# Scores in quarter tiles around the attention products, and the swapped half of v moved by GpSimd instead of DMA

**Trace summary.** The page is one execution under the profiler, slowest core; times in us unless marked ns, Lnnn a source line. Parts: engine busy times, 40 slices in busy tenths (PEclk is TensorE's granted clock), DMA queues, the critical chain, the costliest instruction groups (busy, mean ns, idle before and its releaser), DMA issues.

```text
span 923.9 us, 35614 instructions
## 1 busy us (share of the span) xinstructions
PE 906.3 (98%) x12568; PEld 816.6 (88%) x12568; DVE 672.6 (73%) x1155; ACT 724.5 (78%) x1413; POOL 474.8 (51%) x518
## 2 busy tenths in 40 slices
PE   8799999999999999999999999999999999999996
PEld 7799989998998998999899898899989989899995
DVE  4477777777767777777777777777777777777764
ACT  5578878887887887788788788778878878887885
POOL 4355554554555555455455545545555554554551
PEclk9899999999999999999999999999999999999998
DMA  9798988988998898888889889889889988988835
GB/s 146 142 194 186 197 182 194 186 181 190 191 186 182 194 185 181 193 187 183 188 192 185 183 194 186 181 192 189 184 185 193 185 182 193 187 181 191 185 105 149
DMA packets 703128, 168.42 MB, mean 182 GB/s; under 512 B 538752, under 2 KB 703104, under 8 KB 703104
## 3 DMA queue, kind: packets, MB, share of 16 engines
q1 hardware_dynamic: 701616, 167.76, 86.5%
q10 hardware_dynamic: 1488, 0.33, 0.2%
HBM read 67.37 MB, written 67.11 MB: 146 GB/s over the span
## 4 chain that ended last, share of the span: by engine, by line
PE 96%; SPq 3%; DMA 1%; ACT 0%; issue 0%; DVE 0%
PE s_ps L252 15%; PE att_ps L269 14%; PE prod L234 13%; PE prod L239 13%; PE prod L235 13%; PE t_ps L221 9%; PE t_ps L223 6%; PE t_ps L222 6%; PE pt_ps L280 6%; SPq L154 2%; DMA v_swapped<-ev 1%; SPq L160 0%; SPq L171 0%; ACT y_out L356 0%; DVE y_pre L434 0%
## 5 line engine op out<-in xcount | busy, mean ns | idle before, releaser
L475 POOL TENSOR_TENSOR xt_lo<-xt,xt_hi 128x512 fp32r<-128x512 f32 x255 | 327.7, 1285 | 364.8 <-ACT xt_hi L331 364.8
L239 PE MATMUL prod<-w_hi,xt_lo 128*128 128x256 f32 x1024 | 288.8, 282 | 4.7 <-DMA v_swapped<-ev 4.7
L337 ACT COPY t_sb<-t_ps 128x512 f32<-128x512 f32 x256 | 150.4, 587 | 178.9 <-PE t_ps L223 178.9
L234 PE MATMUL prod<-w_hi,xt_hi 128*128 128x256 f32 x1024 | 289.4, 283 | 0.0
L235 PE MATMUL prod<-w_lo,xt_hi 128*128 128x256 f32 x1024 | 288.5, 282 | 0.0
L343 ACT COPY ev<-prod 128x512 f32<-128x512 f32 x512 | 275.7, 594 | 6.0 <-PE prod L239 5.5
L405 DVE TENSOR_REDUCE row_max<-s_ps 128x8 f32<-128x512 f32 x128 | 88.5, 692 | 217.5 <-PE s_ps L252 217.5
L234 PEld LDWEIGHTS prod<-w_hi,xt_hi 128*128 128x128 f32 x1024 | 193.8, 189 | 23.0 <-ACT ev L343 0.4
L235 PEld LDWEIGHTS prod<-w_lo,xt_hi 128*128 128x128 f32 x1024 | 194.0, 189 | 6.3
L239 PEld LDWEIGHTS prod<-w_hi,xt_lo 128*128 128x128 f32 x1024 | 194.5, 190 | 4.9 <-issue 4.9
L482 POOL TENSOR_TENSOR p_norm<-probs,row_inv 128x256 f32<-128x256 f32 x256 | 151.5, 612 | 73.2 <-DVE row_inv L422 73.2
(11 more groups left out here) (33 smaller groups left out, 871.7 us busy)
## 6 DMA issues: line engine op xcount, KB each, us to landing
out_dram<-y_out SPq DMA_DIRECT2D x128, 512.0 KB, 3.4
x_in<-in_r_x_dram SPq DMA_DIRECT2D x508, 128.0 KB, 3.0
v_swapped<-ev SPq DMA_DIRECT2D x256, 128.0 KB, 2.4
x_in<-in_r_x_dram SPq DMA_DIRECT2D x6, 64.0 KB, 2.9
x_in<-in_r_x_dram ACTq DMA_DIRECT2D x2, 64.0 KB, 2.3
w_in<-in_L_rec_Wk_dram ACTq DMA_DIRECT2D x1, 64.0 KB, 2.1
w_in<-in_L_rec_Wq_dram SPq DMA_DIRECT2D x1, 64.0 KB, 2.3
w_in<-in_L_rec_Wr_dram ACTq DMA_DIRECT2D x1, 64.0 KB, 2.8
```

Source lines behind the costliest of these rows:

```text
L234: pe.matmul(prod[:, h, e], xh, w_hi[:], start=True, stop=False)
L239: last = pe.matmul(prod[:, h, e], xl, w_hi[:], start=False, stop=True)
L475: pool.tensor_tensor(xt_lo[:, r, c], xt[:, r, c], xt_hi[:, r, c], ALU.subtract).then_inc(xt_lo_ready, 1)
```

**Timings so far.**

| quantity | before |
|---|---|
| time, median of 3 runs | 922.66 us |
| the profiled execution's own time | 925.75 us |
| its span | 923.9 us |
| PE busy | 906.3 us (98%) |
| PE weight loads busy (PEld) | 816.6 us (88%) |
| VectorE (DVE) busy | 672.6 us (73%) |
| ScalarE (ACT) busy | 724.5 us (78%) |
| GpSimd (POOL) busy | 474.8 us (51%) |
| chain that ended last | PE 96%, SPq 3%, DMA 1% |
| DMA traffic, mean | 168.42 MB, 182 GB/s |
| queue 1, share of the 16 DMA engines' span | 86.5% |

**Reference program.**

```python
q = x @ Wq; k = x @ Wk; v = x @ Wv; r = x @ Wr        # per batch: 64x128 by 128x128
scores = q @ k.T                                      # 64x64
alphas = softmax(scores, axis=2)
out = relu(r + alphas @ v)                            # 64x128
```

**Modification.**

- Scores: each product over 128 partitions into a 64-wide tile becomes two over 64 partitions, so that four products of 64 by 64 stand on the array, two of each chunk. One half of the depth of every product comes ahead of the attention products, the other half behind them, added to the same PSUM.
- PSUM: scores, transposed probabilities and attention of a pair share four banks (`parts`); t_ps gets a buffer for each chunk.
- Order on PE: transposition of the probabilities of n-1 moves from the middle of step n to its end, behind the second score half, and the attention in step n is that of n-2.
- The other engines follow: residual and relu are three steps behind, x is rounded three steps ahead, ScalarE, VectorE and GpSimd have their work in another order.
- v_swapped is written by four GpSimd copies (64 partitions x 256) in a step; the two DMAs and their wait go.

The diff, without declarations of semaphores and the start-up:

```diff
...
@@ -39,7 +40,7 @@
     QUARTERS = ((0, 0), (1, 1), (0, 1), (1, 0))
     ROUND_A = 2
-    ROUND_Z = (PAIRS - 6) // R
+    ROUND_Z = (PAIRS - 7) // R
     x_blocks = x.flatten_outer_dims().rearrange("(c n i) (q j) -> c q i n j", n=C * T * Q, i=S, q=Q)
     out_chunks = out.flatten_outer_dims().rearrange("(c t p) d -> c p t d", p=P, t=C * T)
@@ -79,11 +80,14 @@
         y_pre = sb("y_pre", [P, 2, C, 2, 2 * D])
         y_out = sb("y_out", [P, R, C, 2, 2, D])
-        t_ps = ps("t_ps", [P, N])
+        t_ps = ps("t_ps", [P, C, N])
         prod = ps("prod", [P, 2, 2, 2 * D])
-        s_ps = ps("s_ps", [P, C, T, M])
-        pt_ps = ps("pt_ps", [P, C, 2, P])
-        att_ps = ps("att_ps", [P, 2, C, 2 * D])
+        parts = ps("parts", [P, 4, 2, 2 * D])
+        s_ps = [parts[:, c, 0].rearrange("p (t m) -> p t m", t=T) for c in range(C)]
+        pt_ps = [parts[:, 2 + c, 0].rearrange("p (h m) -> p h m", h=2) for c in range(C)]
+        att_ps = [[parts[:, 2 * c + e, 1] for e in range(2)] for c in range(C)]
         qk_loaded = sem("qk_loaded")
         rv_loaded = sem("rv_loaded")
...
@@ -164,32 +172,22 @@
                 sp.wait_ge(xt_ready, (n - R) * C + C)
                 load(n, r)
-            def swap_v(n, r):
-                sp.wait_ge(prod_copied, n * 2 * C + 2 * C)
-                for e in range(2):
-                    sp.dma_start(v_swapped[e * M:(e + 1) * M, r].rearrange("p c h d -> p c (h d)"),
-                                 ev[(1 - e) * M:(2 - e) * M, r, :, 1, e].rearrange("p c h d -> p c (h d)"))\
-                      .then_inc(v_moved[r], 16)
             def store(n, r):
                 sp.wait_ge(y_ready, n * C + C)
                 sp.dma_start(out_chunks[n], y_out[:, r].rearrange("p c h e d -> p (c h e) d"))\
                   .then_inc(y_stored[r], 16)
             def step(n, k, r):
-                if exists(n + 2) and exists(n + 2 + R):
-                    reload(n + 2 + R, (r + 2) % R)
-                if exists(n):
-                    swap_v(n, r)
-                if exists(n - 2):
-                    store(n - 2, (r - 2) % R)
+                if exists(n + 3) and exists(n + 3 + R):
+                    reload(n + 3 + R, (r + 3) % R)
+                if exists(n - 3):
+                    store(n - 3, (r - 3) % R)
             load_quad(0, range(2), x_first)
             load_quad(1, range(Q), x_loaded[0])
             for n in range(1, R):
                 load(n, n)
-            run(sp, step, -2, PAIRS + 2)
+            run(sp, step, -3, PAIRS + 3)
             for s in range(R):
                 sp.wait_ge(y_stored[s], 16 * len(range(s, PAIRS, R)))
@@ -198,29 +196,29 @@
             def keep_warm(n):
                 for _ in range(n):
-                    pe.matmul(att_ps[:, 0, 0, 0:P], warm[:], warm[:], start=True, stop=True)
+                    pe.matmul(att_ps[0][0][:, 0:P], warm[:], warm[:], start=True, stop=True)
             pe.wait_ge(warm_ready, 1)
             keep_warm(6)
             pe.wait_ge(qk_loaded, 32)
             pe.wait_ge(ident_ready, 1)
             for n in range(2):
-                last = pe.transpose(pt_ps[:, 0, n], w_in[:, n, :], ident[:])
+                last = pe.transpose(parts[:, 2, 0, n * D:(n + 1) * D], w_in[:, n, :], ident[:])
             last.then_inc(w_t_ready, 1)
             pe.wait_ge(w_t_copied, 1)
-            pe.matmul(t_ps[:, 0:D], w_t[:, 1, :], w_t[:, 0, :], start=True, stop=True).then_inc(g_ready, 1)
+            pe.matmul(t_ps[:, 0, 0:D], w_t[:, 1, :], w_t[:, 0, :], start=True, stop=True).then_inc(g_ready, 1)
             keep_warm(4)
             def project_t(n, r, c):
                 pe.wait_ge(xt_lo_ready, n * C + c + 1)
-                if past(n, 1) or c:
-                    pe.wait_ge(t_copied, n * C + c)
-                else:
+                if past(n, 1):
+                    pe.wait_ge(t_copied, n * C + c - 1)
+                elif c == 0:
                     pe.wait_ge(g_lo_ready, 1)
                 xh, xl = xt_hi[:, r, c], xt_lo[:, r, c]
-                pe.matmul(t_ps[:], g_hi[:], xh, start=True, stop=False)
-                pe.matmul(t_ps[:], g_lo[:], xh, start=False, stop=False)
-                pe.matmul(t_ps[:], g_hi[:], xl, start=False, stop=True).then_inc(t_ready, 1)
+                pe.matmul(t_ps[:, c], g_hi[:], xh, start=True, stop=False)
+                pe.matmul(t_ps[:, c], g_lo[:], xh, start=False, stop=False)
+                pe.matmul(t_ps[:, c], g_hi[:], xl, start=False, stop=True).then_inc(t_ready, 1)
             def product(n, r, c, quarters=None):
                 for h in range(2):
@@ -244,51 +242,58 @@
                 if past(n, 1):
                     pe.wait_ge(shift_ready, n)
-            def score(r):
-                for c in range(C):
-                    for t in range(T):
-                        for b in range(2):
-                            rows = slice(t * P + b * M, t * P + (b + 1) * M)
-                            last = pe.matmul(s_ps[b * M:(b + 1) * M, c, t], xt[:, r, c, rows],
-                                             t_sb[:, r % 2, c, rows], start=True, stop=True)
-                            if c == 1 and t == T - 1:
-                                last.then_inc(s_ready, 1)
+            def score(n, r, second, attended):
+                if second:
+                    pe.wait_ge(s_begun, n * 4 + 4)
+                    if attended:
+                        pe.wait_ge(att_begun, n * 4 - 8)
+                    pe.sem_inc(s_resumed, 1)
+                for t in range(T):
+                    for a, b in QUARTERS:
+                        c = a ^ second
+                        d, rows = slice(a * M, (a + 1) * M), slice(t * P + b * M, t * P + (b + 1) * M)
+                        last = pe.matmul(s_ps[c][b * M:(b + 1) * M, t], xt[d, r, c, rows], t_sb[d, r % 2, c, rows],
+                                         start=not second and t == 0, stop=bool(second), skip_group_check=True)
+                        if t == T - 1:
+                            last.then_inc(s_ready if second else s_begun, 1)
             def await_attend(n, k, r):
                 pe.wait_ge(pt_copied, n + 1)
-                pe.wait_ge(v_moved[r], k * 32 + 32)
+                pe.wait_ge(v_moved, n * 4 + 4)
                 if past(n, 1):
                     pe.wait_ge(y_added, n * C)
-            def attend(r):
+            def attend(r, scored):
                 for c in range(C):
                     for h in range(2):
                         for e, b in QUARTERS:
                             half = slice(e * M, (e + 1) * M)
                             v = ev[half, r, c, 1, e, h] if e == b else v_swapped[half, r, c, h]
-                            last = pe.matmul(att_ps[b * M:(b + 1) * M, e, c, h * D:(h + 1) * D],
-                                             p_t[half, r % 2, c, h, b * M:(b + 1) * M], v, start=True, stop=True)
-                            if c == 1 and h == 1:
-                                last.then_inc(att_ready, 1)
+                            last = pe.matmul(att_ps[c][e][b * M:(b + 1) * M, h * D:(h + 1) * D],
+                                             p_t[half, r % 2, c, h, b * M:(b + 1) * M], v,
+                                             start=c == 1 or not scored, stop=True, skip_group_check=True)
+                            if h == 1:
+                                last.then_inc(att_ready if c == 1 else att_begun, 1)
             def transpose_p(n, r):
                 pe.wait_ge(p_ready, n + 1)
-                if past(n, 1):
-                    pe.wait_ge(pt_copied, n)
                 for c in range(C):
                     for h in range(2):
-                        last = pe.transpose(pt_ps[:, c, h],
-                                            p_norm[:, r % 2, c, 2 * h:2 * h + 2].rearrange("p a b -> p (a b)"), ident[:])
+                        last = pe.transpose(pt_ps[c][:, h], p_norm[:, r % 2, c, 2 * h:2 * h + 2].rearrange("p a b -> p (a b)"),
+                                            ident[:])
                 last.then_inc(pt_ready, 1)
             def step(n, k, r):
-                scored, attended = exists(n + 1), exists(n - 1)
-                def await_quarters():
+                scored, attended, transposed = exists(n + 1), past(n, 2) and exists(n - 2), past(n, 1) and exists(n - 1)
+                def await_block():
                     if scored:
                         await_score(n + 1)
                     if attended:
-                        await_attend(*at(n, k, r, -1))
+                        await_attend(*at(n, k, r, -2))
                 if scored:
                     project_t(n + 1, (r + 1) % R, 0)
@@ -296,20 +301,22 @@
                     product(n, r, 0)
                 elif not past(n, 0):
                     product(0, 0, 0)
-                if attended:
-                    transpose_p(n - 1, (r - 1) % R)
                 if scored:
                     project_t(n + 1, (r + 1) % R, 1)
```

(107 more changed lines are left out.)

**Forecast.** PE was taken to bound the kernel at 7.01 us a step; 128 steps of about 0.17 us saved make 22 us, against 1 or 2 us of longer drain, giving 902 us, 8 times in 10 between 884 and 945.

**Effect.** The kernel now needs 2.3% less time.

The changed kernel takes 901.24 us (median of 4, 900.81 to 902.41), against 922.4 us before in the same comparison; the ratio is 0.9773, with a 95% interval of 0.9757 to 0.979. The profiled execution after took 901.68 us with a span of 899.9 us, 24.0 us under the span before; the granted TensorE clock is 0.998 of full speed (2.4 GHz level), 0.993 before. The execution profiled before, 925.75 us, took longer than any of the four timed ones (921.46 to 923.03), so the spans differ by 2.8 us more than the medians, which are 21.2 us apart.

The account below looks back on a forecast made before the run.

Parts of the forecast that it names:

- What bounds it: Whole step: PE bounds the kernel with 7.01 us of unbroken work; only its own work counts while the others keep up.
- The border between scores and attention: Middle of three tile-shape changes in a PE step: it goes, as both use 64 by 64 tiles, saving 0.15 to 0.2 us.
- The way out: Tile-shape change behind the attention, about 0.2 us, paid by the first projection: the transpositions take it over.
- The pace of the short sets: Scores on PE: a slot with four products and four weight loads keeps 0.06 us, loads following 0.05 us apart.
- The strongest case against: Scores: 64-column quarter sets take 0.13 us like the attention's, 0.98 us more, kernel near 1,025 us; slower in any way 0.26.
- The sum: Whole kernel: 128 steps of about 0.17 us saved are 22 us, against 1 or 2 us for a longer drain.
- a longer drain: End of the kernel: costs 1 or 2 us against the 22 us saved in the steps.
- The v DMAs: The two DMAs that moved v before the change: hardly waited for, with no saving put in the sum.
- GpSimd was bounded at 6.2 us of a step: GpSimd with four added copies, each at most 0.61 us: 6.2 us of about 6.8, tight but off the path.

**Why the prediction was right.**

The main cause of the 21 us: TensorE, busy for 98% of the time before and after, changes its tile shape (the part of its array that one product takes) twice in a step instead of three times, and the last change falls to the transpositions, where it is cheaper. That shortens a step from 7.007 to 6.862 us, 18.6 us in 128 steps. With the scores put back to 128-deep tiles alone, the border between scores and attention returns, the attention takes 1.03 instead of 0.88 us, and the kernel 913.55 instead of 901.24 us. With the transpositions moved in between attention and the second score half, two borders more with the same products, it takes 945.15 us.

- What bounds it. The prediction counted TensorE's own step alone, provided the others keep up. In the steady steps that held; at the start and the end TensorE waited for others, see below.
- The border between scores and attention was put at 0.15 to 0.2 us, from the 0.2 us that the projection behind the attention took too long. Measured, 0.15 us. The way out was said to go to the transpositions, with no gain for it in the sum: they rose by 0.15 us (0.44 to 0.59) where the projection fell by 0.20, so moving it gained another 0.05.
- The pace of the short sets. A set is four matmul records side by side in 64x64 tiles, and a product takes two records. A quarter set of 64 columns was kept at 0.06 us, because the weight loads of one set of the attention followed those of the set before by 0.05 us. It is 0.52 / 8 = 0.065 us, and with a border ahead of the first half the scores grew by 0.06 us. The two loads 0.05 us apart were no pace: the second was taken early while the first set stood at the border, and later sets followed each other by 0.11 us. So this term came out well on a weak reason. The strongest case against, that such a set goes no faster than one of 128 columns and the kernel ends near 1,025 us, did not come about.
- The sum was 0.17 us a step and 22 us, less 1 or 2 us for a longer drain. Both terms were mis-sized, in opposite ways: the step saved 0.145 us (18.6 us), and the ends gave something back where they were to cost something, 2.6 us by the medians and 5.4 by the two profiled executions; the one before, at 925.75 us, was slower than all timed ones. That 902 us lies so near 901.24 is partly luck.
- The v DMAs were called hardly waited for. In the steady part that holds: with v moved by DMA again the step was the same 6.86 us and the kernel took 902.12 us. At the ends of the profiled execution before, they were waited for 4.7 and 1.8 us, and the first wait brought the clock down (0.57 of full speed from 26 to 34 us), which made the scores and the attention behind it 1.7 us longer. The prediction left all this out of its sum. The copies were not needed for most of it: with v by DMA, but the attention a step later and all else as changed, 0.7 us of waiting was left.
- GpSimd was bounded at 6.2 us of a step, by taking the time of a normalisation for each copy. A copy takes 0.40 us and GpSimd is busy for 5.3 us of a step; in the steady steps it does not set the pace.

Two parts of the change depend on each other. With quarter tiles but the transpositions back in the middle of a step it takes 911.55 us, with scores of full depth and the transpositions behind 913.55, with neither 916.62. So quarter tiles are worth 5.1 us without the move and 12.3 with it. Of the 10.3 us that the transpositions in the middle cost, 5.1 us are 27 idle spells of 0.19 us ahead of the projection, one at each jump of the loop by their number. There the quarter score products end the loop's round. In the kernel with two borders more they end it too, and the spell is 0.08 us; where transpositions or attention end the round, it does not appear. Why the issue falls behind was not tried. With neither part, copies, buffers and distances together give 5.2 us.

**What to carry to other kernels.**

Where the engine of the matmuls has no gaps, look for the same products taking different times in different places: an attention of 1.03 or 0.88 us and a projection of 0.43 or 0.23 us were the price of a change of tile shape, written in the chain of waits. Put products of one shape side by side, even if one kind must be split in two to have that shape and each piece grows a little (here 0.06 us for 0.15 gained). Then ask which work pays for the way out (here another 0.05 gained), and what stands ahead of the loop's jump: quarter score products there cost 0.25 us at a jump (0.19 idle and a projection 0.06 longer), transpositions or attention nothing that shows.

**What the runs showed of the hardware.**

- A change of tile shape costs 0.10 us ahead of a score half (0.62 against 0.52), 0.15 ahead of the attention (1.03 against 0.88) or the transpositions (0.59 against 0.44), and 0.20 ahead of a 512-column projection (0.43 against 0.23), in five arrangements alike. At such a border the first weight load starts with its matmul (both at 401.71 us) and not ahead of it, as it does inside the stretch of 64x64 tiles (400.15 and 400.21).
- Four fp32 matmul records of 64x64 with 64 columns, each with its weight load (half of four products), go through in 0.065 us; in the kernel before, two records of 128x64 took (1.08 - 0.10) / 16 = 0.061, if the border into them is also 0.10. The smaller tiles cost nearly nothing though they double the instructions.
- The same order and tiles on TensorE with v by DMA (168.50 MB, a DMA share of 0.90 from 100 to 180 us) and with v copied by GpSimd (134.95 MB, 0.75) took 6.86 us a step either way.
- After TensorE had stood for 4.7 us, near 28 us in the kernel before, its granted clock was 0.57 of full speed from 26 to 34 us, near the 1.2 GHz level; the same 32 score records took 1.91 us there and 1.08 later. From 34 us on it was 1.00 again.
